# Row sums of the second half of the queries in an attention stage: summed on GpSimd, with one product with ones behind them

**Profiler page.** One profiled execution on the slowest core, in us unless ns is written; L12 is line 12 of the kernel. 1 busy time (PEld: TensorE's weight loads), 2 busy tenths in 40 slices (PEclk: granted clock), 3 DMA queues, 4 the chain that ended last, 5 costly groups with the idle time before them and its releaser, 6 DMA issues. The chain is left out here.

```text
span 3043.2 us, 40577 instructions
## 1 busy us (share of the span) xinstructions
PE 2348.5 (77%) x13163; PEld 1600.3 (53%) x13163; DVE 2159.2 (71%) x2750; ACT 1242.2 (41%) x2024; POOL 1683.1 (55%) x969
## 2 busy tenths in 40 slices
PE   6986999995999999986647766517867776785886
PEld 5763444444898888882225544305524543552553
DVE  5475777763566556654554665549999999999998
ACT  2110444443555455441215455525544444553443
POOL 0006720004777777757720333348887887887886
PEclk9995999997999999997778877759988997997999
DMA  6725456445888888869952332289877786986772
GB/s 244 241 107 131 98 120 171 106 137 168 272 265 264 267 263 263 267 207 295 326 192 84 139 115 99 99 202 246 220 188 212 215 220 168 231 228 166 230 199 73
DMA packets 321027, 588.81 MB, mean 193 GB/s; under 512 B 33089, under 2 KB 132689, under 8 KB 316290
## 3 DMA queue, kind: packets, MB, share of 16 engines
q1 hardware_dynamic: 290370, 516.57, 57.2%
q0 software_dynamic: 24672, 67.27, 7.7%
q10 hardware_dynamic: 5856, 3.41, 0.5%
HBM read 460.79 MB, written 126.22 MB: 193 GB/s over the span
## 5 line engine op out<-in xcount | busy, mean ns | idle before, releaser
L1851 POOL TENSOR_TENSOR scan_inp<-scan_ub,scan_bc 128x2048 f32<-128x2048 f32 x128 | 584.0, 4563 | 198.7 <-DVE scan_kept L1963 150.2
L1829 ACT ACTIVATE scan_decay<-scan_dtb,scan_a 128x512 f32<-128x512 f32 x512 | 351.8, 688 | 250.1 <-DVE scan_state L1963 189.7
L1883 PE MATMUL scan_ug_ps<-scan_xc,scan_tern_ug 128*128 128x256 f32 x2048 | 300.5, 304 | 133.7 <-DVE scan_h L1984 130.5
L1883 PEld LDWEIGHTS scan_ug_ps<-scan_xc,scan_tern_ug 128*128 128x128 f32 x2048 | 275.9, 206 | 200.2 <-issue 198.4
L992 POOL TENSOR_TENSOR moe_gu_lo<-moe_gu_in,moe_gu_hi 128x2048 fp32r<-128x2048 f32 x64 | 296.2, 4628 | 71.9 <-ACT moe_gu_hi L1073 71.3
L753 ACT ACTIVATE att_probs<-att_st_ps 128x1024 f32<-128x1024 f32 (+1 forms) x192 | 154.9, 811 | 302.3 <-PE att_st_ps L677 207.2
L1975 DVE TENSOR_TENSOR scan_out<-scan_state,scan_bc 128x512 f32<-128x512 f32 x384 | 257.5, 670 | 12.3 <-PE scan_y_ps L1912 11.1
L1963 DVE TENSOR_TENSOR_SCAN scan_state<-scan_decay,scan_inp 128x512 f32<-128x512 f32 x192 | 229.9, 1219 | 29.4 <-POOL scan_inp L1851 19.8
L1963 DVE TENSOR_TENSOR_SCAN scan_state<-scan_decay,scan_carry,scan_inp 128x512 f32<-128x512 f32 x192 | 241.6, 1280 | 8.9 <-ACT scan_decay L1829 6.0
L982 POOL COPY moe_index<-moe_tokens_of 128x2 uint32 (+1 forms) x64 | 72.5, 1132 | 303.9 <-DVE moe_tokens_of L1101 303.4
L780 DVE TENSOR_REDUCE att_top<-att_s_ps 128x1 f32<-128x512 f32 (+3 forms) x256 | 147.9, 590 | 121.0 <-PE att_s_ps L658 65.1
(11 more groups left out here) (232 smaller groups left out, 5527.6 us busy)
## 6 DMA issues: line engine op xcount, KB each, us to landing
scan_tern_ug<-tern SPq DMA_DIRECT2D x128, 512.0 KB, 7.6
moe_gu_in<-in_w_gate SPq DMA_DIRECT2D x64, 512.0 KB
moe_gu_in<-in_w_up SPq DMA_DIRECT2D x64, 512.0 KB
moe_d_in<-in_w_down SPq DMA_DIRECT2D x64, 512.0 KB, 3.8
y_rows<-moe_y SPq DMA_DIRECT2D x64, 512.0 KB, 5.5
scan_dtb<-m_dt SPq DMA_DIRECT2D x128, 256.0 KB, 6.2
scan_ub<-m_u SPq DMA_DIRECT2D x128, 256.0 KB, 9.2
scan_tern_down<-tern SPq DMA_DIRECT2D x128, 256.0 KB, 6.3
```

Of the source, the lines that this page charges most:

```text
L1829: nc.scalar.activation(decay[:, Q % 2], dtb[:, d % 2, j], ACT.Exp, scale=a_sb[:, CG * d + j, g:g + 1]).then_inc(decay_done, 1)
L1851: nc.gpsimd.tensor_tensor(inp[:, k % 2], ub[:, d % 2], bc[:, (n * SG + g) % BCS, 0, :].unsqueeze(1).broadcast_to([P, CG, CH]), ALU.mult).t ...
L1883: mm = nc.tensor.matmul(ug_ps[:, which], tern_ug[:, F % 4, which, P * k:P * (k + 1)], xc[:, part, k, SUB * sub:SUB * (sub + 1)], start=(k ...
```

**Old kernel.**

| what | value |
|---|---|
| time, median of 3 runs | 3048.8 us (3048.71 to 3063.66) |
| the profiled execution: time, span | 3045.01 us, 3043.2 us |
| PE, DVE, ACT, POOL busy, of the span | 77%, 71%, 41%, 55% |
| attention, first to last exponential | 290.6 to 692.9 us |
| in 444 to 494 us: PE, DVE, ACT, POOL busy | 48.32, 36.69, 21.34, 0.00 of 50 us |
| granted TensorE clock there | 1.00 |

**Computes.**

```python
kqv = (x @ Wqkv + bqkv).reshape(b, s, 3, NUM_HEADS, HEAD_SIZE)
q, k, v = kqv[:, :, 0], kqv[:, :, 1], kqv[:, :, 2]
scores = jnp.einsum('bsnh,btnh->bnst', k, q) / math.sqrt(HEAD_SIZE)
scores = jnp.triu(scores) + -10000.0 * jnp.tril(ones, k=-1)
attn = jax.nn.softmax(scores, axis=2)
out = jnp.einsum('bnkq,bknh->bqnh', attn, v)
...
x = x + attention(xn) + moe(xn)      # layer 0
x = x + mamba(xn) + ternary_ffn(xn)  # layer 1
```

**Patch.** The products with ones for queries 512 to 1023 are taken out. GpSimd adds the eight probability tiles of that half into one accumulator (seven additions in a turn, of 4 x 512 columns first), and TensorE makes one product of it with ones, in step 1 of the next turn. The products with ones of queries 0 to 511 stay, one step later than before. The probabilities have three buffers, not two; the scatter's 128 stores are spread over the turns, 16 at the start of each; ScalarE takes a turn's last sums in step 1 of the next turn, and after the last turn once more.

```diff
@@ -556,7 +556,8 @@
         q, k = (sb(n, [P, 2, HPG, L], F32R) for n in ("q", "k"))
         v = sb("v", [P, 2, TQ, P], F32)
         ones = sb("ones", [P, HD], F32)
-        probs = sb("probs", [P, 2, HPG, CH], F32)
+        PROBS = 3
+        probs, acc = sb("probs", [P, PROBS, HPG, CH], F32), sb("acc", [P, HPG, CH], F32)
         ident, ident_b = sb("ident", [P, P], F32), sb("ident_b", [P, P], BF16)
         mask, maskT = sb("mask", [P, P], BF16), sb("maskT", [P, P], BF16)
         top = sb("top", [P, HPG, TQ], F32)
@@ -571,10 +572,13 @@
         consts_loaded, ones_set = sem("consts_loaded"), sem("ones_set")
         loaded = [[sem(f"loaded{b}{pair}") for pair in range(PAIRS)] for b in range(2)]
         v_loaded, top_loaded, stored = ([sem(f"{n}{b}") for b in range(2)] for n in ("v_loaded", "top_loaded", "stored"))
-        (scores_ready, top_taken, top_done, top_turned, less_top_done, scoresT_ready, probs_done, pv_done, taken,
-         recip_done, out_done) = (sem(n) for n in (
+        (scores_ready, top_taken, top_done, top_turned, less_top_done, scoresT_ready, probs_done, o_done, r_done, summed,
+         total_taken, sums_taken, recip_done, out_done) = (sem(n) for n in (
              "scores_ready", "top_taken", "top_done", "top_turned", "less_top_done", "scoresT_ready", "probs_done",
-             "pv_done", "taken", "recip_done", "out_done"))
+             "o_done", "r_done", "summed", "total_taken", "sums_taken", "recip_done", "out_done"))
+        DIRECT = CH // P
+        RS = DIRECT + 1
+        ADDS = NSTEPS - DIRECT - 1
         beside = background(ctx, sem)
         block = ctx.enter_context(nc.Block())
 
@@ -677,20 +681,33 @@
                         mm = nc.tensor.matmul(st_ps[:, pair, h, 0:P], ident_b[:, :], maskT[:, :], start=False, stop=True)
                 mm.then_inc(scoresT_ready, 1)
 
-            def values(b, turn, n, which):
-
+            def values(b, turn, n):
                 half, kb = STEPS[n]
                 first, w = width(n)
-                if which == 0:
-                    pe.wait_ge(probs_done, turn * NSTEPS * PAIRS + PAIRS * (n + 1) + 2)
+                pe.wait_ge(probs_done, turn * NSTEPS * PAIRS + PAIRS * (n + 1) + 2)
                 if kb == 0:
-                    pe.wait_ge(taken, turn * 4 + 2 * half + which + 1)
+                    pe.wait_ge(total_taken, turn * 2 + half + 1)
                 for i in range(HPG):
                     c = slice(HD * i, HD * (i + 1))
-                    mm = nc.tensor.matmul((o_ps, r_ps)[which][c, first - CH * half:CH],
-                                          v[:, b, kb, c] if which == 0 else ones[:, :],
-                                          probs[:, n % 2, i, 0:w], start=(kb == 0), stop=(first + P == CH * (half + 1)))
-                mm.then_inc(pv_done, 1)
+                    mm = nc.tensor.matmul(o_ps[c, first - CH * half:CH], v[:, b, kb, c], probs[:, n % PROBS, i, 0:w],
+                                          start=(kb == 0), stop=(first + P == CH * (half + 1)))
+                mm.then_inc(o_done, 1)
+
+            def sums_direct(turn, n):
+                first, w = width(n)
+                if n == 0:
+                    pe.wait_ge(sums_taken, turn * 2 + 2)
+                for i in range(HPG):
+                    mm = nc.tensor.matmul(r_ps[HD * i:HD * (i + 1), first:CH], ones[:, :], probs[:, n % PROBS, i, 0:w],
+                                          start=(n == 0), stop=(n == DIRECT - 1))
+                mm.then_inc(r_done, 1)
+
+            def sums_added(turn):
+                pe.wait_ge(summed, (turn + 1) * ADDS + ADDS)
+                pe.wait_ge(sums_taken, turn * 2 + 3)
+                for i in range(HPG):
+                    mm = nc.tensor.matmul(r_ps[HD * i:HD * (i + 1), :], ones[:, :], acc[:, i, :], start=True, stop=True)
+                mm.then_inc(r_done, 1)
 
             def visit(g, b, turn, more):
                 pe.wait_ge(top_loaded[b], 16 * (g + 2))
@@ -710,22 +727,25 @@
                         if s == 0 and n:
                             if n == 1:
                                 pe.wait_ge(v_loaded[b], 16 * (g + 1))
-                            values(b, turn, n - 1, 0)
+                            values(b, turn, n - 1)
                         if s == 0 and more and n == LAST_TOP_STEP + 1:
                             turn_top(turn + 1)
                         if s == 1 and n < NSTEPS:
                             scoresT(b, turn, n, 1)
-                        if s == 2 and n:
-                            values(b, turn, n - 1, 1)
+                        if s == 2 and n == 1:
+                            sums_added(turn - 1)
+                        if s == 2 and 2 <= n < 2 + DIRECT:
+                            sums_direct(turn, n - 2)
 
             pe.wait_ge(consts_loaded, 64)
-            pe.wait_ge(ones_set, 3)
+            pe.wait_ge(ones_set, 4)
             for u in range(NPIECES):
                 if u % (2 * len(PIECES)) == 0:
                     pe.wait_ge(loaded[0][u // (2 * len(PIECES))], 96)
                 piece(0, 0, u)
             turn_top(0)
             turns(pe, visit)
+            sums_added(NG * 2 - 1)
 
         @block.scalar
         def _(act):
@@ -734,13 +754,17 @@
             act.dma_start(mask[:, :], consts["mask"]).then_inc(consts_loaded, 16)
             act.dma_start(maskT[:, :], consts["maskT"]).then_inc(consts_loaded, 16)
 
-            def take(b, turn, half):
-
-                for which, (dst, src) in enumerate(((total, o_ps), (sums, r_ps))):
-                    act.wait_ge(pv_done, turn * NSTEPS * 2 + 2 * (4 if half == 0 else NSTEPS) - 1 + which + 4)
-                    if half == 0:
-                        act.wait_ge(out_done, turn + 1)
-                    nc.scalar.activation(dst[:, b, CH * half:CH * (half + 1)], src[:, :], ACT.Copy).then_inc(taken, 1)
+            def take_total(b, turn, half):
+                act.wait_ge(o_done, turn * NSTEPS + (DIRECT if half == 0 else NSTEPS) + PROBS)
+                if half == 0:
+                    act.wait_ge(out_done, turn + 1)
+                nc.scalar.activation(total[:, b, CH * half:CH * (half + 1)], o_ps[:, :], ACT.Copy).then_inc(total_taken, 1)
+
+            def take_sums(b, turn, half):
+                act.wait_ge(r_done, turn * RS + RS + half)
+                if half == 0:
+                    act.wait_ge(out_done, turn + 1)
+                nc.scalar.activation(sums[:, b, CH * half:CH * (half + 1)], r_ps[:, :], ACT.Copy).then_inc(sums_taken, 1)
 
             def visit(g, b, turn, more):
                 for n in range(NSTEPS):
@@ -748,26 +772,38 @@
                     for pair in range(PAIRS):
                         act.wait_ge(scoresT_ready, turn * NSTEPS * PAIRS + PAIRS * n + pair + 1)
                         if pair == 0:
-
-                            act.wait_ge(pv_done, turn * NSTEPS * 2 + 2 * n + 2)
-                        nc.scalar.activation(probs[:, n % 2, 2 * pair:2 * pair + 2, 0:w], st_ps[:, pair, :, 0:w],
+                            act.wait_ge(o_done, turn * NSTEPS + n + 1)
+                            before = n - PROBS
+                            if 0 <= before < DIRECT:
+                                act.wait_ge(r_done, turn * RS + before + 2)
+                            else:
+                                act.wait_ge(summed, turn * ADDS + ADDS + (max(before - DIRECT, 1) if before >= 0 else before + 1))
+                        nc.scalar.activation(probs[:, n % PROBS, 2 * pair:2 * pair + 2, 0:w], st_ps[:, pair, :, 0:w],
                                              ACT.Exp, scale=SCALE).then_inc(probs_done, 1)
-                    if n == 4:
-                        take(b, turn, 0)
-                take(b, turn, 1)
+                    if n == 1:
+                        take_sums(1 - b, turn - 1, 1)
+                    if n == DIRECT:
+                        take_total(b, turn, 0)
+                    if n == DIRECT + 1:
+                        take_sums(b, turn, 0)
+                take_total(b, turn, 1)
             turns(act, visit)
+            take_sums(1, NG * 2 - 1, 1)
 
         @block.vector
         def _(dve):
             for b in range(2):
                 nc.vector.memset(f32(k[QROWS:QROWS + 1, b, :, :]), 1.0).then_inc(ones_set, 1)
             nc.vector.memset(ones[:, :], 1.0).then_inc(ones_set, 1)
+            nc.vector.memset(acc[:, :, :], 0.0).then_inc(ones_set, 1)
             beside["start"](dve)
 
             dve.sem_inc(top_taken, 2)
             dve.sem_inc(probs_done, PAIRS)
-            dve.sem_inc(pv_done, 4)
-            dve.sem_inc(taken, 2)
+            dve.sem_inc(o_done, PROBS)
+            dve.sem_inc(summed, ADDS)
+            dve.sem_inc(total_taken, 1)
+            dve.sem_inc(sums_taken, 1)
             dve.sem_inc(out_done, 2)
             for b in range(2):
                 dve.sem_inc(stored[b], 16)
@@ -795,7 +831,8 @@
                         maximum(turn + 1, u)
```

(37 more changed lines are left out.)

**Effect.** Run time went up by 1.2%.

The changed kernel takes 3087.9 us (median; 3084.0 to 3092.5), the kernel before, beside it, 3049.7 us: a ratio of 1.0115, with a 95% interval of 1.0083 to 1.0148. It is slower, and beyond the prediction's range.

What follows compares the result with a forecast made beforehand. TensorE and VectorE together were taken to bound the attention where the change acts. Saving -24 us, late sums +11 and last turn +11.5 came to about -2 us: 3047 us, within 3031 to 3066 us.

Steps and rivals of the forecast that it cites:

- the price of the late sums: Middle turns: the reciprocal waits some 3.5 us for next-turn sums; about 1.8 us lost in each of six turns, 11 us.
- VectorE's slack: VectorE's 1.81 us of slack before its first maximum, set against the reciprocal's wait of some 3.5 us.
- The saving, forecast at 24 us: Products with ones leaving TensorE: 3.2 us in steps 4 to 9, 0.3 us net elsewhere; 3.5 us in each of seven turns.
- The last turn: Last turn, without pieces: GpSimd's stores and additions, 46 us, pace exponentials and sums, which end about 11.5 us later.
- The rival named in the prediction: Middle turns: additions beside VectorE's work hold up probability buffers, 3 us in each of seven turns, about 3068 us; slower, chance 0.21.

**Why the prediction was wrong.**

It forecast 3047 us, within 3031 to 3066 us; the kernel took 3087.9 us.

- **The main cause.** The sums of the second half of the queries come in the next turn's step 1, so VectorE starts its reciprocal about 4 us later (in the turn shown 9.7 us behind the negated maxima where it was 5.8 us) and is late for the next maxima. TensorE, which before waited at most 0.48 us anywhere in these turns, waits about 2 us for them in each, and behind five of six such waits its granted clock falls from 1.00 to 0.50, 2.4 to 1.2 GHz. With GpSimd's additions kept clear of VectorE's work, taking the sums late instead of early made seven turns 19.9 us longer (392.6 against 372.7 us) and the time 3073.9 instead of 3047.0 us. The same lateness put into the kernel before, with nothing else changed, made seven turns 20.2 us longer.
- **The step that failed: the price of the late sums.** The prediction priced them at 1.8 us in each of six turns, 11 us, by VectorE's slack, at the clock of the kernel before. At full clock that is about right: with the lateness alone the turns that held 1.00 took 53.6 and 53.9 us, against 52.2 us. The wait's second price was left out: the turns behind whose wait the clock fell took 56.1 to 57.2 us. That it is the wait which lets the clock fall there, and not the delay alone, is shown by products of zeros put into the wait, in the kernel with the last turn's sums made by products again: the wait shrank from 2.0 to 0.3 us, the clock held behind it in six of six turns where it had fallen in six of six, and turns of 54.5 to 54.8 us became 51.9 to 52.5 us. Both runs also had turns of 60 to 62 us, with falls elsewhere, which this does not explain. The Trainium skill's page "TensorE: Matmul & The Clock Gate", section "A second HAM failure mode: psum-queue depth-cycling", tells of another kernel in which short and frequent idle times between groups of products made the clock swing between its two levels; this trace agrees as to the swing, with 1.00, 0.54, 0.78 and 1.00 in successive windows of 5 us, here behind one wait of 2 us.
- **The saving, forecast at 24 us, did not come.** It was also reckoned at full clock. With the sums early and no overlap a turn at 1.00 took 50.1 us against 52.2, 2.1 us less, though that run keeps the narrow products of the last three steps (0.85, 0.64 and 0.40 us in the kernel before), which the change takes out too; so the 3.5 us a turn forecast for the whole change are neither confirmed nor refuted. But the clock did not hold: two of seven turns of that run fell to a mean of 0.82 and took 57.9 us, without a long wait of TensorE ahead of the fall, and the run as a whole was within noise of the kernel before (3047.0 against 3051.1 us). That the products taken off TensorE are the reason is likely but not shown, since GpSimd's additions run beside them.
- **The overlap was not seen.** The prediction took GpSimd's additions as free for VectorE in the middle turns. They slow its operations from SBUF: the combination of the maxima from 0.17 to 1.27 us, the ternary work from 5.8 to 8.9 us. With the sums early, and the additions of the last three steps made into an unused tile, this cost 1.4 us a turn at full clock, and the time was 3050.5 against 3047.0 us. In the changed kernel it hides behind the late sums: the slowed ternary work ends 9.0 us behind the negated maxima and the sums come 0.66 us after it. The late sums are enough without it, by the two runs above; whether the overlap alone would let the clock fall in the changed kernel, whose TensorE comes to the maxima 0.9 us earlier than in the run that tested it, is not shown.
- **The last turn was foreseen in kind, not in size.** The prediction gave 11.5 us; the turn grew by 22.7 us, and with its sums made by products again it took 44.1 instead of 63.8 us. GpSimd's stores and additions, put at 46 us from the turn's start, ended 61.0 us behind the negated maxima. The stores began 9.6 us behind them (5.7 us in the turns before), after two additions that took 8.4 us where they take 4.5 in other turns, beside VectorE's ternary work; the stores took 23.0 us, not 21. The additions then took 28.4 us from first to last, not some 25, beside the last ternary work, which took 24 us where it took 5.8.
- **The rival named in the prediction**, buffers of probabilities held up by the additions in the middle turns, did not occur: all of ScalarE's waits for GpSimd, 17.2 us, lie in the last turn. The time still ended beyond its 3068 us, for another reason.

By size: in the profiled executions the seven turns cost 27.4 us and the last one 22.7 us, 50 us in the attention; the stages behind it were 9 us shorter, which stays unexplained, and the medians differ by 38 us. An estimate by differences of the medians: five of the eight products taken out and one put back, without late sums and overlap, -4 us (forecast -24 for all eight); late sums 27 us (forecast 11); overlap 3.5 us (not forecast); last turn 12 us (forecast 11.5, though its profiled share is 22.7). Together that is 39 us, near the 38 measured; each part is uncertain by several us, since executions of one kernel differ by 8 to 37 us.

What stays open: why VectorE's ternary work ran at full speed, and the additions beside it slowly, at the end of the last turn but one, and the other way round in the turns before; and what makes the clock fall, in some turns and not in others, in the middle of the maxima or just behind the negated maxima, where TensorE waited under 1 us at a time.

**What to carry to other kernels.**

Before moving work off a busy TensorE, ask whom it will then wait for, and for how long: here TensorE held 1.00 in the kernel before, where it waited at most 0.48 us at a time, and a wait of 1.6 us put into that kernel lengthened the turn by 1.4 to 1.7 us where the clock held behind it, by 3.9 to 5.0 us where it fell. A value that comes "in the next turn" is free only if the engine that needs it has slack of that size ahead of its next work on the path; a one-line wait put into the kernel before measures this cost without building the change. When work goes to an engine that only fills gaps, look at the turn that has no gaps, the last one.

**What was not expected of the hardware.**

- During waits of 1.54 to 1.64 us of TensorE, or close behind them, its granted clock fell in four of six cases, with waits of 1.75 to 2.43 us in 17 of 18 middle turns of three kernels (within 2.1 us of the wait's end); at the same place, with waits of at most 0.51 us, it fell in none of 24 turns of four kernels. The clock also fell where no such wait stood. Turns of the same kernel so differ by up to 8 us.
- An addition of 128x16 elements on VectorE took 1266 ns beside GpSimd's additions, where it took 175 ns: an operation that meets an addition ends just behind the addition's end (within 0.04 us in each of seven cases), so what it pays is what is left of the addition, whatever its own size. Of a middle turn's six ternary operations of 128x1024 two were lengthened, from 0.74 to 2.86 and from 1.28 to 2.29 us, and the others not. Maxima that read PSUM were not slowed (690 against 689 ns), and neither was the one reciprocal of 128x1024 that ran beside additions (6.54 us, 3.6 us of it beside them, in the run with additions into an unused tile).
